# One stage for output projection, layer norms and self-attention's projections; rounding at the end of the feed-forward moved to VectorE

## What was changed

The output projection no longer has a block of its own: `project_self` is given the `Projection` object and does it tile by tile. TensorE projects four tiles first (`AHEAD`), into one bank of its own and the three banks of q, k and v; then each later tile's output projection is put between the transposes and the projections of earlier tiles. VectorE does statistics, normalisations, low weights (all three, GpSimd none) and low parts in an interleaved order. GpSimd makes the inverse roots tile by tile. `xin` and `xno` become rings of four and three tiles. The barrier with the freeing of semaphores stands ahead of the merged stage. `gT` and the mask use buffers that are free by then.

In the feed-forward, ScalarE only adds `MAGIC`. VectorE multiplies, and two tiles later subtracts `MAGIC`, takes the minimum with 127 and writes bf16; the earlier clip on VectorE and ScalarE's second pass go.

```diff
+                projection.prepared(sp)          # end of attend and of attend_self
...
+    def prepared(self, sp):
+        sp.wait_ge(self.w_loaded, 16)
+        sp.wait_ge(self.x_biased, NT)
...
-def project_self(nc, x_sb, ident, w_q, ...
+def project_self(nc, x_sb, ident, projection, source, w_q, ...
+    AHEAD = 4
...
+        NI, NO = AHEAD, AHEAD - 1
+        xin = m.sb("xin", [P, NI, D])
+        xno = m.sb("xno", [P, NO, D])
+        y_ps = m.ps("yps", [P, D])
+        y_banks = [y_ps] + p_ps + [y_ps] * (NT - AHEAD)
...
+                for r, t in ((0, 0), (0, 1), (1, 0), (0, 2), (1, 1), (0, 3), (1, 2), (1, 3)):
+                    inverse(r, t)
+                for t in range(AHEAD, NT):
+                    inverse(0, t)
+                    inverse(1, t)
...
-                for b in range(B):
-                    statistics(0, b, x_sb, None)
-                for b in range(B):
-                    normalise(0, b, x_sb, xin, xin_done)
-                    statistics(1, b, xin, xin_done)
-                for b in range(B):
-                    normalise(1, b, xin, xno, xno_done)
-                for i in (1, 2):
-                    low_weights(dve, i)
-                for t in range(NT):
...
+                def outputs(t):
+                    projection.vector(dve, t, y_banks[t])
+                    statistics(0, t, x_sb[:, t, :], x_done)
+
+                def once(t):
+                    if t >= NI:
+                        dve.wait_ge(turned, t - NI + 1)
+                    normalise(0, t, x_sb[:, t, :], xin[:, t % NI, :], xin_done)
+                    statistics(1, t, xin[:, t % NI, :], xin_done)
+
+                def twice(t):
+                    if t >= NO:
+                        dve.wait_ge(turned, t - NO + 1)
+                    normalise(1, t, xin[:, t % NI, :], xno[:, t % NO, :], xno_done)
...
+                outputs(0)
+                outputs(1)
+                once(0)
+                outputs(2)
+                once(1)
+                twice(0)
+                low_weights(0)
+                twice(1)
+                outputs(3)
+                once(2)
+                low_weights(1)
+                low_parts(0)
+                twice(2)
+                once(3)
+                low_weights(2)
+                twice(3)
+                for t in range(NT):
+                    if t + 1 < NT:
+                        low_parts(t + 1)
+                    if t + AHEAD < NT:
+                        outputs(t + AHEAD)
+                        once(t + AHEAD)
+                        twice(t + AHEAD)
...
+                for t in range(AHEAD):
+                    outputs(t)
                 turn(0)
                 for t in range(NT):
                     if t + 1 < NT:
                         turn(t + 1)
+                    if t + AHEAD < NT:
+                        outputs(t + AHEAD)
                     pe.wait_ge(low_done, 2 * (t + 1))
...
+                high_weights(0)
+                high_weights(1)
                 act.wait_ge(g_loaded, 32)
                 copy_turned(0)
+                high_weights(2)
```

In `feed_forward`, VectorE and then ScalarE:

```diff
-                for i in range(HT + 1):
-                    if i < HT:
-                        f = hs[:, i, :, :].rearrange("p b t -> p (b t)")
-                        dve.tensor_tensor(f, f, scale_all[:, :], ALU.mult).then_inc(mult_done, 1)
-                    if i:
-                        f = hs[:, i - 1, :, :].rearrange("p b t -> p (b t)")
-                        dve.wait_ge(mult_done, i)
-
-                        dve.tensor_scalar(f, f, 127.0, -128.0, ALU.min, ALU.max).then_inc(clipped, 1)
+                def quantised(i):
+
+                    dve.wait_ge(rounded, i + 1)
+                    if i >= 3:
+                        dve.wait_ge(y_step, i - 2)
+                    dve.tensor_scalar(hq[:, i % 3, :], hs[:, i, :, :].rearrange("p b t -> p (b t)"), MAGIC, 127.0,
+                                      ALU.subtract, ALU.min).then_inc(hq_done, 1)
+
+                for i in range(HT):
+                    f = hs[:, i, :, :].rearrange("p b t -> p (b t)")
+                    dve.tensor_tensor(f, f, scale_all[:, :], ALU.mult).then_inc(mult_done, 1)
+                    if i >= 2:
+                        quantised(i - 2)
+                quantised(HT - 2)
+                quantised(HT - 1)
...
-                    act.wait_ge(clipped, i + 1)
+                    act.wait_ge(mult_done, i + 1)
                     act.activation(f, f, ACT.Identity, bias=magic[:, 0:1]).then_inc(rounded, 1)
-                    act.wait_ge(rounded, i + 1)
-                    if i >= 3:
-                        act.wait_ge(y_step, i - 2)
-                    act.activation(hq[:, i % 3, :], f, ACT.Identity, bias=magic[:, 1:2]).then_inc(hq_done, 1)
```

More of the change, by code:

```diff
@@ L930, with __init__, prepare @@
 class Projection:
[L933 to L938, removed]
+    def __init__(self, x_sb, w, bias_sb):
+        self.x, self.w, self.bias_sb = x_sb, w, bias_sb
+    def prepare(self, m, wT, bias):
+        self.wT, self.bias = wT, bias
+        self.w_loaded, self.bias_loaded, self.x_biased = m.sem("w_loaded"), m.sem("bias_loaded"), m.sem("x_biased")
     def load(self, sp):
@@ L947, in add_bias, with begin @@
             pool.tensor_tensor(self.x[:, t, :], self.x[:, t, :], self.bias_sb[:, :], ALU.add).then_inc(self.x_biased, 1)
+    def prepared(self, sp):
+        sp.wait_ge(self.w_loaded, 16)
+        sp.wait_ge(self.x_biased, NT)
+    def begin(self, m):
+        self.y_done, self.x_done = m.sem("y_done"), m.sem("x_done")
     def tensor(self, pe, t, y, source):
         b, q = divmod(t, TPS)
-        if t == 0:
-            pe.wait_ge(self.w_loaded, 16)
         for g in range(G):
@@ L959, in vector @@
         dve.wait_ge(self.y_done, t + 1)
-        dve.wait_ge(self.x_biased, t + 1)
         dve.tensor_tensor(self.x[:, t, :], y[:, :], self.x[:, t, :], ALU.add).then_inc(self.x_done, 1)
@@ L980, in _, with project_self @@
                     projection.tensor(pe, t, y_ps[t % 2], source)
-def project_self(nc, x_sb, ident, w_q, w_k, w_v, gammaT, betaT, q_sb, k_sb, v_sb):
+def project_self(nc, x_sb, ident, projection, source, w_q, w_k, w_v, gammaT, betaT, q_sb, k_sb, v_sb):
     PASSES = ((0, 0), (1, 0), (0, 1))
+    AHEAD = 4
     with ExitStack() as ctx:
@@ L995, in project_self @@
         xg = m.sb("xg", [P, 2, KQ, P])
-        stats = m.sb("stats", [P, NT, 6])
+        stats = [m.sb(f"stats{i}", [P, NT, 6]) for i in range(2)]
         mv = [m.sb(f"mv{i}", [P, NT, 2]) for i in range(2)]
         rstd = [m.sb(f"rstd{i}", [P, NT]) for i in range(2)]
-        half = m.sb("half", [P, NT])
-        xin = m.sb("xin", [P, NT, D])
-        xno = m.sb("xno", [P, NT, D])
+        half = m.sb("half", [P, 1])
+        NI, NO = AHEAD, AHEAD - 1
+        xin = m.sb("xin", [P, NI, D])
+        xno = m.sb("xno", [P, NO, D])
         xT = [m.sb(f"xT{i}", [P, 2, 2, KQ, P], F32R) for i in range(2)]
@@ L1007, in project_self @@
         wl_done = [m.sem(f"wl_done{i}") for i in range(3)]
-        stats_done, mv_done, root_step, rstd_done = m.sem("stats_done"), m.sem("mv_done"), m.sem("root_step"), m.sem("rstd_done")
-        xin_done, xno_done = m.sem("xin_done"), m.sem("xno_done")
+        stats_done = [m.sem(f"stats_done{i}") for i in range(2)]
+        mv_done = [m.sem(f"mv_done{i}") for i in range(2)]
+        rstd_done = [m.sem(f"rstd_done{i}") for i in range(2)]
+        root_step, xin_done, xno_done = m.sem("root_step"), m.sem("xin_done"), m.sem("xno_done")
         scaled, turned, high_done, low_done = m.sem("scaled"), m.sem("turned"), m.sem("high_done"), m.sem("low_done")
         p_done, p_copied = m.sem("p_done"), m.sem("p_copied")
-        def low_weights(eng, i):
-            eng.wait_ge(wh_done, i + 1)
-            eng.tensor_tensor(wl[i][:, :, :], w[i], wh[i][:, :, :].bitcast(F32), ALU.subtract).then_inc(wl_done[i], 1)
+        x_done = projection.x_done
         with nc.Block() as block:
@@ L1019, in _ @@
             def _(sp):
-                for s, columns in ((gam, gammaT), (bet, betaT)):
-                    sp.dma_start(s[:, :], columns).then_inc(g_loaded, 16)
                 for i, a in enumerate((w_q, w_k, w_v)):
                     sp.dma_start(w[i], a.rearrange("(k p) n -> p k n", p=P)).then_inc(w_loaded[i], 16)
+                    if i == 0:
+                        for s, columns in ((gam, gammaT), (bet, betaT)):
+                            sp.dma_start(s[:, :], columns).then_inc(g_loaded, 16)
             @block.gpsimd
@@ L1027, in _ @@
                 pool.memset(half[:, :], -0.5).then_inc(root_step, 1)
[L1028 to L1034, removed]
@@ L1035, in _, with inverse @@
-                low_weights(pool, 0)
+                steps = 1
+                def inverse(r, t):
+                    nonlocal steps
+                    pool.wait_ge(mv_done[r], t + 1)
+                    pool.tensor_scalar(rstd[r][:, t:t + 1], mv[r][:, t, 1:2], LN_EPS, None, ALU.add).then_inc(root_step, 1)
```

(80 more changed lines are left out.)

## The program it belongs to

```python
x = x + xattn(layernorm(x), ctx)                    # ends in: out @ Wo.T + bo
h = layernorm(x)                                    # no gamma, beta
x_norm = layernorm(h) * gamma + beta                # inside the self-attention
q = x_norm @ w_q;  k = x_norm @ w_k;  v = h @ w_v
...
scale = 127.0 / clip(max(abs(h), axis=-1), 1e-5)    # end of feed-forward
h = clip(round(h * scale), -128, 127) / scale
y = h @ w2q.T                                       # h comes from a SiLU
```

## Where the time went without the edit

| | before |
|---|---|
| time, median of 3 | 2704.95 us (2704.71 to 2706.55) |
| profiled execution, its own time | 2705.51 us |
| its span in the trace | 2703.7 us |
| TensorE busy | 2454.1 us (91%) |
| VectorE busy | 2245.5 us (83%) |
| ScalarE busy | 2029.6 us (75%) |
| GpSimd busy | 253.4 us (9%) |

### Profiler output for the unedited kernel

One profiled execution on the slowest core, in us unless ns is written; L12 is line 12 of the kernel. 1 busy time (PEld: TensorE's weight loads), 2 busy tenths in 40 slices (PEclk: granted clock), 3 DMA queues, 4 the chain that ended last, 5 costly groups with the idle time before them and its releaser, 6 DMA issues. The chain is left out here.

```text
span 2703.7 us, 37313 instructions
## 1 busy us (share of the span) xinstructions
PE 2454.1 (91%) x12550; PEld 1191.3 (44%) x12553; DVE 2245.5 (83%) x1747; ACT 2029.6 (75%) x2263; POOL 253.4 (9%) x234
## 2 busy tenths in 40 slices
PE   6999999979999994999999999999999995949695
PEld 3555555545555541333333333333333332733272
DVE  3799999989999996889998888999898995270486
ACT  3788888868788874888878898888888882448376
POOL 1122121231212103100000000000000001001000
PEclk9999999989999996999999999999999997979898
DMA  4343333323333334545564545454544441038000
GB/s 179 117 163 117 128 141 138 129 106 128 144 135 128 113 132 102 168 114 125 121 174 122 121 116 129 110 133 112 134 112 122 111 109 47 1 144 187 1 1 31
DMA packets 153380, 313.87 MB, mean 116 GB/s; under 512 B 15296, under 2 KB 15552, under 8 KB 151744
## 3 DMA queue, kind: packets, MB, share of 16 engines
q1 hardware_dynamic: 151728, 304.46, 38.9%
q0 software_dynamic: 1568, 8.39, 0.9%
HBM read 197.32 MB, written 115.47 MB: 116 GB/s over the span
## 5 line engine op out<-in xcount | busy, mean ns | idle before, releaser
L802 ACT ACTIVATE a_pr<-a_sps 128x1024 f32<-128x1024 f32 x1024 | 992.5, 1023 | 180.8 <-PE a_sps L695 149.7
L847 DVE TENSOR_TENSOR a_total<-a_pr,a_total 128x2048 f32<-128x2048 f32 x440 | 1014.0, 2305 | 93.5 <-ACT a_pr L802 50.1
L383 ACT ACTIVATE c_copied<-c_sps 128x1024 bf16<-128x1024 f32 x640 | 630.5, 1025 | 197.6 <-PE c_sps L442 139.2
L695 PE MATMUL a_sps<-a_qs,a_ks 98*128 98x512 f32 x2048 | 619.0, 424 | 30.7 <-DMA a_ks<-keys_low 18.2
L695 PEld LDWEIGHTS a_sps<-a_qs,a_ks 98*128 98x128 f32 x2048 | 347.0, 189 | 509.9 <-ACT a_pr L802 438.5
L708 PE MATMUL a_ops<-a_pr,a_v 128*32 128x512 f32 x4096 | 548.0, 607 | 0.1
L480 DVE TENSOR_REDUCE c_direct<-c_sps 128x2 f32<-128x1024 f32 x384 | 464.9, 1221 | 50.5 <-PE c_sps L442 49.2
L489 DVE TENSOR_TENSOR c_top<-c_copied,c_top 128x2048 bf16<-128x2048 bf16 x300 | 365.2, 1217 | 2.0 <-ACT c_copied L383 0.7
L442 PE MATMUL c_sps<-c_kh,context_qh 32*128 32x512 f32 x2048 | 318.7, 504 | 36.8 <-DVE c_direct L480 22.0
L416 PE MATMUL c_pps<-context_parts,context_wk 128*128 128x512 f32 x1152 | 335.4, 418 | 18.0 <-DVE c_kl L474 11.5
L422 PE MATMUL c_pps<-context_wv,context_parts 128*128 128x512 f32 x1152 | 336.1, 419 | 0.0
(11 more groups left out here) (199 smaller groups left out, 1431.8 us busy)
## 6 DMA issues: line engine op xcount, KB each, us to landing
a_ks<-keys_high SPq DMA_DIRECT2D x256, 256.0 KB, 3.8
keys_high<-c_kh SPq DMA_DIRECT2D x32, 1024.0 KB, 4.4
keys_low<-c_kl SPq DMA_DIRECT2D x32, 1024.0 KB, 6.7
values<-c_vs SPq DMA_DIRECT2D x32, 1024.0 KB, 8.1
a_ks<-keys_low SPq DMA_DIRECT2D x128, 256.0 KB, 4.5
a_v<-values SPq DMA_DIRECT2D x128, 256.0 KB, 2.7
context_cx<-in_context SPq DMA_DIRECT2D x32, 768.0 KB, 4.2
a_qs<-queries_high SPq DMA_DIRECT2D x16, 256.0 KB
```

Of the source, the lines that this page charges most:

```text
L383: act.activation(copied[:, a // 2 % 2, a % 2, :], s_ps[SLOTS[s * NS + n]][:, :, :].rearrange("p e k -> p (e k)"), ACT.Copy).then_inc(s_cop ...
L695: last = pe.matmul(s_ps[SLOTS[u]][:, e, :], ks[:, s, j, t * P:(t + 1) * P], qs[:, r, j, :], start=True, stop=True)
L802: act.activation(pr[:, u % NP, :, :], s_ps[SLOTS[u]][:, :, :], ACT.Exp).then_inc(exp_done, 1)
L847: dve.tensor_tensor(to, unit, to, ALU.add).then_inc(summed, 2)
```

## A guess before measuring

One engine at a time was taken to hold the kernel: TensorE, then VectorE for 29 us, then TensorE, with ScalarE pacing the end. 2705 - 24 - 6.5 = 2674.5 us, say 2674; range 2665 to 2684.

## On the chip

| | before | after |
|---|---|---|
| time, median of 4 | 2704.88 us (2704.71 to 2706.55) | 2675.32 us (2672.89 to 2676.71) |
| profiled execution | 2705.51 us | 2674.92 us |
| its span | 2703.7 us | 2673.1 us |

What follows compares the result with a forecast made beforehand.

Steps and rivals of the forecast that it cites:

- 24 us for the stage: Merged stage, output projection to projections: 29 us less 2 us of transposes and 5 us of gaps, plus 2 us, saved.
- 6.5 us for the tail: End of the feed-forward: sixteen steps at 0.48 us less would be 7.7 us; 6.5 us taken as saved.
- the time from the end of the output projection to the first projection: Before the change: 29 us of VectorE's norms and low weights, with TensorE busy 3.7 us at a clock of 0.52.
- the faster first projections: Start of the projections in the merged stage: about 2 us more saved, as they no longer start on a slow clock.
- the barrier in its new place: Merged stage: the barrier moves but does not go, a gap of about 1 us for TensorE.
- 1.7 us ahead of the second transpose: Merged stage: TensorE's second transpose waits behind the first low-weight subtraction of 2.28 us, a gap of about 1.7 us.
- 2 us ahead of the first projection: Merged stage: the first projection waits for the second subtraction and the low parts, a gap of about 2 us.
- the way to the other side: Projections, 66 us: short gaps halve the clock for half their length, giving back 33 us, near 2707; slower 0.03.
- ScalarE's two passes: Old end of the feed-forward: 16 x (1.13 + 1.15), pacing a step at some 2.22 us.
- slow first matmuls: End of the feed-forward: TensorE starts 1.2 us earlier but must make these up, so 6.5 us is taken.
- the norms run under the output projection: Merged stage: early tiles' norms run under later tiles' output projection, no work removed; main mechanism of the 24 us.
- four output projections as filler: Merged stage: four tiles' output projections kept back to fill TensorE under the projections' start; no size of its own.

## Review

### Why the prediction was right

The kernel went from 2704.88 to 2675.32 us mainly because of one wait. TensorE had stood for 26.2 us (16.8 + 9.4 us in the trace of before) while VectorE made the layer norms of all eight tiles and the low weights. It now has work through nearly all of that time: the waits that are left for it are 4.0 us, and after the first projection it waits for nothing until the last v copy. The barrier in its new place costs 0.9 us, and work at the full clock gives about 3 us: the transposes of the first two tiles take about 2 us in place of 3.65 us, and the first projection 8.51 in place of 9.87 us. Together the stage between the end of the cross-attention and the last v copy is 24.05 us shorter. The new end of the feed-forward is the other 6.41 us. With the new stage and the old end of the feed-forward the kernel took 2681.91 us, with the old stage and the new end 2699.68 us, against 2705.39 us for the kernel before in the same runs: 23.5 + 5.7 = 29.2 us, so the halves add.

**The sum.** It was forecast at 24 us for the stage and 6.5 us for the tail, 2674 us in all. The terms came out at 24.05 and 6.41 us. That the stage fits to 0.1 us is in part luck, since two terms inside it were off and offset each other: the time from the end of the output projection to the first projection was taken as 29 us and was 29.85 us (16.83 us of wait, 3.65 us of transposes, 9.36 us of wait), and the faster first projections were taken as 2 us and gave 1.36 us.

**The new gaps.** Forecast were about 1 us for the barrier in its new place, 1.7 us ahead of the second transpose and 2 us ahead of the first projection. The trace has 0.9, 2.14 and 1.71 us, and 0.20 us more ahead of the first transpose. The second was too small because of something the forecast lacked: behind VectorE's 2.28 us subtraction the next normalisation waited another 0.46 us for GpSimd's inverse root. That root, 0.57 us as the median of sixteen in the stage, took 2.46 us while VectorE subtracted. With the three subtractions put behind all norms, no root took over 0.72 us.

**The clock.** The forecast put about 2 us on a projection that no longer starts on a slow clock. From its first matmul to the transposes behind it the first projection took 9.87 us before, with a granted clock of 0.50 in its first 3 us, and takes 8.51 us after. The forecast also kept, as the way to the other side, that short gaps pull the clock down. They did not: over the 10 us that hold the 2.14 and 1.71 us waits the granted clock is 1.00. Four transposes right after the 2.14 us wait take 0.63 us. In the kernel with all eight output projections ahead of the first transpose and v's weight split earlier, four transposes right after a 4.39 us wait take 1.12 us, at a granted clock of 0.50 (timelines of TensorE, the changed kernel, then that one):

```profile
2265.31 0.63 PE L1130 MATMUL s_tps<-all_ident,s_xin 128*128 128x128 f32 x4 [2.14 <-DVE s_xno L1063]
```

```profile
2277.40 1.12 PE L1133 MATMUL s_tps<-all_ident,s_xin 128*128 128x128 f32 x4 [4.39 <-DVE all_x L966]
```

The two levels are 1.2 and 2.4 GHz. At the end of the feed-forward in the changed kernel the weight loads of the bf16 matmuls come 0.43 us apart at first, and then 116 of them in 24.92 us, 0.215 us each (timeline of TensorE's weight loads):

```profile
2639.69 24.92 PEld L1686 LDWEIGHTS f_h<-all_w2q,f_hq 128*128 128x128 bf16 x116 [0.21 <-issue]
```

The Trainium skill, "TensorE: Matmul & The Clock Gate", section "Wait — 56ns, not 53.3ns?", gives 426.7 and 215.7 ns from one 512-column matmul to the next at these two levels; the trace agrees.

**The tail.** The forecast had ScalarE's two passes as the pace of the old end, 2.22 us a step, and about 1.74 us after the change, with some of the gain lost to slow first matmuls. In the trace of before TensorE waited 10.5 us for ScalarE in twelve waits; after, it waits once, 5.3 us at the start, and runs its 128 matmuls in 30.0 us without a gap. Its first matmul comes 1.66 us sooner after the first multiplication by the scale (forecast: 1.2 us), and the quicker pace behind it gives the other 4.75 us. With the new tail alone the tail took 34.57 us against 40.69 us.

**What the mechanism lacked.** The forecast told one story for the 24 us, that the norms run under the output projection, with four output projections as filler. The change holds two: it overlaps, and it lets a tile's projection start once that tile is ready. With the order by tile but no overlap 12.9 us of the 24.05 us stayed (2685.58 us); with the overlap but every transpose held until all norms were made, 16.0 us stayed (2681.07 us). Both attack the same wait, so they do not add (28.9 against 24.05 us), and neither alone gives the whole.

A third part is in both of these numbers, and the forecast gave it no term: q's low weight moved from GpSimd to VectorE. In the kernel before, VectorE's eight second normalisations took 8.03 us, although four first ones took 1.88 us. One of the eight took 4.68 us, against a median of 0.55 us; it began 0.12 us after GpSimd's subtraction for q's low weight, which took 4.52 us (timelines of VectorE and GpSimd, before):

```profile
2280.35 1.88 DVE L1051 TENSOR_SCALAR s_xin<-all_x,s_mv,s_rstd 128x512 f32<-128x512 f32 x4
...
2289.26 8.03 DVE L1051 TENSOR_SCALAR s_xno<-s_xin,s_mv,s_rstd 128x512 f32<-128x512 f32 x8
```

```profile
2291.11 4.52 POOL L1015 TENSOR_TENSOR s_wl<-self_q,s_wh 128x2048 fp32r<-128x2048 f32 x1
```

So GpSimd's subtraction cost VectorE 4.1 us, and on VectorE it costs about 2.2 us (two of them start 2.20 us apart). An estimate from these rows is that the move alone is worth about 1.9 us; no run shows it by itself.

The filler is worth about 1 us at most as far as the runs show: with all eight output projections first the kernel took 2675.54 us against 2675.32 us, with a stage of 112.11 against 110.96 us. That held only once ScalarE split v's weight ahead of the first tile's copies; with that one operation behind them the same kernel took 2685.02 us. The changed kernel itself, with its filler, was not run with v's weight split earlier.

### What to carry to other kernels

Where engines take turns in stages, add up what the bottleneck engine waits for and at which clock it resumes, then walk the new order on paper tile by tile with durations from the trace; here that gave each of the new gaps to within half a microsecond, and the stage to 0.1 us with some luck. Ask separately what overlap and what early start are worth, since both draw on the same wait, and either alone may be the smaller edit. When a tile order is changed on one engine, look at the in-order queues of the others: one ScalarE operation of 1.9 us, left where the changed kernel had it while the output projections moved ahead, made the stage 6.0 us longer (9.5 us by the median times).

### What the runs showed of the hardware

In the changed kernel a GpSimd operation on a 128 x 1 tile took 0.57 us, but 2.46 us when it began 0.25 us into VectorE's 2.28 us subtraction of two SBUF tensors: it ended 0.43 us after the subtraction. VectorE's other two subtractions each went with a GpSimd operation of 2.17 us whose median is 0.22 us. The Trainium skill, "SBUF — State Buffer", section "SBUF: two separate sides", states that the two engines share one pair of ports, held as an exclusive lock for a whole instruction, also between a VectorE operation with two SBUF inputs and a GpSimd operation that reads SBUF; the trace agrees. The delay goes both ways here: a VectorE normalisation that took 0.55 us as a median took 4.68 us when it began 0.12 us into a GpSimd subtraction of 4.52 us. In a chain where VectorE waits for GpSimd's small result, a VectorE subtraction placed between the two held that result back until it had ended, and VectorE then still waited 0.46 us.
